# Expert stage of a ViT block: runs of four first and four second layers, and the sum over experts on GpSimd

**Profiler page.** One profiled execution on the slowest core, in us unless ns is written; L12 is line 12 of the kernel. 1 busy time (PEld: TensorE's weight loads), 2 busy tenths in 40 slices (PEclk: granted clock), 3 DMA queues, 4 the chain that ended last, 5 costly groups with the idle time before them and its releaser, 6 DMA issues.

```text
span 861.0 us, 16890 instructions
## 1 busy us (share of the span) xinstructions
PE 827.8 (96%) x5014; PEld 403.9 (47%) x5014; DVE 630.1 (73%) x1427; ACT 506.0 (59%) x1162; POOL 136.8 (16%) x188
## 2 busy tenths in 40 slices
PE   5999999999999999999985999999999999999997
PEld 2455555555555555555553333333333333333332
DVE  1477788878878787787864677777777777777776
ACT  1376666666766766666643555555555555555554
POOL 0122222323223232232312000000000000000000
PEclk9899999999999999999955999999999999999999
DMA  9455455364453554544070366777667876777662
GB/s 359 168 211 205 147 211 189 149 230 163 179 222 139 203 207 145 212 178 162 5 152 5 75 146 146 147 169 153 146 142 148 169 150 144 146 150 169 147 145 65
DMA packets 54144, 137.78 MB, mean 160 GB/s; under 512 B 12256, under 2 KB 49504, under 8 KB 50144
## 3 DMA queue, kind: packets, MB, share of 16 engines
q1 hardware_dynamic: 54112, 137.38, 56.8%
HBM read 130.10 MB, written 7.26 MB: 160 GB/s over the span
## 4 chain that ended last, share of the span: by engine, by line
PE 94%; DVE 3%; ACT 1%; issue 1%; DMA 1%; DVEq 0%; SPq 0%; ACTq 0%
PE psum L488 23%; PE psum L496 22%; PE psum L334 16%; PE psum L384 7%; PE psum L372 6%; PE psum L398 6%; PE psum L442 3%; PE psum L467 3%; PE psum L457 2%; PE psum L419 2%; PE psum L409 1%; PE psum L431 1%; PE psum L420 1%; PE psum L432 1%; DMA xt<-x_in 1%
## 5 line engine op out<-in xcount | busy, mean ns | idle before, releaser
L615 ACT ACTIVATE gelu<-psum,b_full 128x788 f32<-128x788 f32 x256 | 220.9, 913 | 163.5 <-PE psum L488 163.5
L864 DVE SCALAR_TENSOR_TENSOR weighted<-psum,b_sb,wb 128x394 f32<-128x394 f32 x256 | 160.7, 628 | 100.4 <-PE psum L496 87.0
L488 PE MATMUL psum<-x,w_gamma 64*128 64x394 f32 x1024 | 207.0, 523 | 5.3 <-ACT gelu L615 5.0
L496 PE MATMUL psum<-gelu,w_sb 128*64 128x394 f32 x1024 | 198.8, 510 | 0.0
L334 PE MATMUL psum<-xt,tok_w_sb 128*64 128x392 f32 x768 | 156.4, 518 | 6.7 <-DMA xt<-x_in 6.7
L488 PEld LDWEIGHTS psum<-x,w_gamma 64*128 64x128 f32 x1024 | 89.2, 188 | 120.5 <-ACT gelu L615 81.5
L880 DVE TENSOR_TENSOR result<-weighted,result 128x394 f32<-128x394 f32 x224 | 125.4, 560 | 0.1
L496 PEld LDWEIGHTS psum<-gelu,w_sb 128*64 128x64 f32 x1024 | 62.4, 136 | 120.7 <-issue 88.1
L541 ACT ACTIVATE probs<-psum,nmax 99x197 f32<-99x197 f32 x256 | 108.3, 430 | 3.2 <-DVE nmax L748 3.2
L748 DVE TENSOR_REDUCE nmax<-psum 99x2 f32<-99x394 f32 x128 | 69.4, 563 | 50.0 <-PE psum L372 50.0
L917 POOL TENSOR_TENSOR probs<-probs,rsums 99x394 f32<-99x394 f32 x64 | 55.7, 871 | 207.7 <-DVE rsums L753 207.7
(11 more groups left out here) (92 smaller groups left out, 809.2 us busy)
## 6 DMA issues: line engine op xcount, KB each, us to landing
xt<-x_in SPq DMA_DIRECT2D x31, 2352.0 KB, 8.8
wb<-w_rows SPq DMA_DIRECT2D x64, 788.0 KB, 9.6
tokens_out<-result SPq DMA_DIRECT2D x32, 197.0 KB, 8.6
xt<-x_in SPq DMA_DIRECT2D x3, 784.0 KB, 6.4
w_rows<-w_turned SPq DMA_DIRECT2D x48, 16.0 KB, 6.3
h_store<-w_in SPq DMA_DIRECT2D x1, 512.0 KB, 6.1
w_sb<-w_in SPq DMA_DIRECT2D x1, 256.0 KB, 10.7
tok_w_sb<-tok_w_in SPq DMA_DIRECT2D x1, 192.0 KB, 2.3
```

The costliest lines, as they stand in the source:

```text
L488: last = nc.tensor.matmul(z1_banks[e % 2][:, half, 0:T], w1_gamma[a:b, e, :], x2[p][a:b, :], start=True, stop=True)
L496: last = nc.tensor.matmul(y_bank[e % 4][D * half:D * half + D, 0:T], w2_sb[:, e, :], gelu[e % 4][:, half, :], start=True, stop=True)
L615: nc.scalar.activation(gelu[e % 4][:, :, :], z1_banks[e % 2][:, :, 0:T], ACT.Gelu, bias=b1_full[:, e:e + 1]).then_inc(gelu_ready, 1)
L864: nc.vector.scalar_tensor_tensor(weighted[e % 2][:, :], y_bank[e % 4][:, 0:T], b2_sb[:, e:e + 1], wb[p][:, e, :], ALU.add, ALU.mult)\
```

**Old kernel.**

| what | value |
| --- | --- |
| time, median of 3 (lowest to highest) | 861.68 us (857.94 to 862.9) |
| the profiled execution: its own time, its span | 862.83 us, 861.0 us |
| TensorE (PE) busy | 827.8 us, 96% of the span |
| VectorE (DVE) busy | 630.1 us, 73% |
| ScalarE (ACT) busy | 506.0 us, 59% |
| GpSimd (POOL) busy | 136.8 us, 16% |
| PE in 500 to 600 us | 100.00 us busy, granted clock 1.00 |
| VectorE, ScalarE in 500 to 600 us | 73.92 us, 57.16 us busy |
| GpSimd in 500 to 600 us | 4.12 us busy, 8 copies |
| DMA share in 500 to 600 us | 0.72, at 155 GB/s |
| chain that ended last | PE 94% of the span; first layers (L488) 23%, second layers (L496) 22% |

**Reference program.**

```python
h = tok(x, W, b)                      # 128 images, 14x14 patches of 16x16x3 -> 64 features
h = concatenate([cls_tok, h], axis=1) # 197 tokens per image
h = h + attn(layernorm(h), Wq, Wk)
h = h + ffn(layernorm(h), ...)

def ffn(x, gamma, beta, Wr, br, W1, b1, W2, b2):   # E = 8 experts, K = 2, H = 128, D = 64
    xn = (x - mu) * rsqrt(var + EPS) * gamma + beta
    logits = einsum('bsd,de->bse', xn, Wr) + br
    top_vals, top_idx = top_k(logits, K)
    w = softmax(top_vals)             # w_full: w at the two chosen experts, 0 elsewhere
    y = 0
    for e in range(E):
        h = gelu(einsum('bsd,dh->bsh', xn, W1[e]) + b1[e], approximate=False)
        y_e = einsum('bsh,hd->bsd', h, W2[e]) + b2[e]
        y = y + y_e * w_full[..., e, None]
    return y
```

**Patch.** First layers and second layers come in runs of four instead of two. First layers have three pairs of PSUM banks instead of two, second layers two banks instead of four, so the third second layer of a run takes the bank of the first. Every expert has its own gelu buffer, and there are four buffers of weighted outputs instead of two. The additions move from VectorE to GpSimd, with the copy of the next input among them. Buffers of the first stage (`sq*`, `xn`, `z`) now lie where those of the second stage come later.

```diff
@@ -103,9 +103,6 @@
         stat1 = sb("stat1", [P, T])
         stat2 = sb("stat2", [P, T])
 
-        sq1_hi, sq1_lo, sq2_hi, sq2_lo = (sb(name, [P, T], f32r) for name in ("sq1_hi", "sq1_lo", "sq2_hi", "sq2_lo"))
-        xn = [sb(f"xn{p}", [P, T]) for p in range(2)]
-        z = [sb(f"z{p}", [P, T]) for p in range(2)]
         nmax = sb("nmax", [C, 4, 2])
         psums = sb("psums", [C, 4, 2])
         rsums = sb("rsums", [C, 4, 2])
@@ -203,23 +200,28 @@
 
 
         with ExitStack() as early:
-            def sb_early(name, shape):
-                return early.enter_context(nc.sbuf_tensor(name, shape, f32))
+            def sb_early(name, shape, dt=f32):
+                return early.enter_context(nc.sbuf_tensor(name, shape, dt))
 
             xt = [sb_early(f"xt{p}", [P, KC, 2, 2 * PATCHES]) for p in range(2)]
             xnT = [sb_early(f"xnT{p}", [C, 2, 2, P]) for p in range(2)]
             probs = [sb_early(f"probs{b}", [C, 2, N]) for b in range(2)]
             probsT = [sb_early(f"probsT{b}", [C, 2, N]) for b in range(2)]
+            sq1_hi, sq1_lo, sq2_hi, sq2_lo = (
+                sb_early(name, [P, T], f32r) for name in ("sq1_hi", "sq1_lo", "sq2_hi", "sq2_lo"))
+            xn = [sb_early(f"xn{p}", [P, T]) for p in range(2)]
+            z = [sb_early(f"z{p}", [P, T]) for p in range(2)]
 
 
         x2 = [sb(f"x2_{p}", [P, T]) for p in range(2)]
         wb = [sb(f"wb{p}", [P, E, T]) for p in range(2)]
-        gelu = [sb(f"gelu{b}", [P, 2, T]) for b in range(4)]
-        weighted = [sb(f"weighted{b}", [P, T]) for b in range(2)]
+        gelu = [sb(f"gelu{e}", [P, 2, T]) for e in range(E)]
+        weighted = [sb(f"weighted{b}", [P, T]) for b in range(4)]
         result = [sb(f"result{p}", [P, T]) for p in range(2)]
 
-        z1_banks = [psum[:, 0:2, :], psum[:, 2:4, :]]
-        y_bank = banks[4:8]
+        GROUP = E // 2
+        z1_banks = [psum[:, 0:2, :], psum[:, 2:4, :], psum[:, 4:6, :]]
+        y_bank = banks[6:8]
 
         x2_ready = sem("x2_ready")
         z1_done = sem("z1_done")
@@ -482,29 +484,29 @@
                 def first_layer(u, p, e):
                     if e == 0:
                         pe.wait_ge(x2_ready, u + 1)
-                    wait(pe, gelu_ready, E * u + e - 1)
+                    wait(pe, gelu_ready, E * u + (e - 2 if e > 2 else min(e, 1) - 1))
                     for half in range(2):
                         a, b = D * half, D * half + D
-                        last = nc.tensor.matmul(z1_banks[e % 2][:, half, 0:T], w1_gamma[a:b, e, :], x2[p][a:b, :],
+                        last = nc.tensor.matmul(z1_banks[e % 3][:, half, 0:T], w1_gamma[a:b, e, :], x2[p][a:b, :],
                                                 start=True, stop=True)
                     last.then_inc(z1_done, 1)
 
                 def second_layer(u, p, e):
                     pe.wait_ge(gelu_ready, E * u + e + 1)
-                    wait(pe, weighted_ready, E * u + e - 3)
+                    wait(pe, weighted_ready, E * u + e - 1)
                     for half in range(2):
-                        last = nc.tensor.matmul(y_bank[e % 4][D * half:D * half + D, 0:T], w2_sb[:, e, :],
-                                                gelu[e % 4][:, half, :], start=True, stop=True)
+                        last = nc.tensor.matmul(y_bank[e % 2][D * half:D * half + D, 0:T], w2_sb[:, e, :],
+                                                gelu[e][:, half, :], start=True, stop=True)
                     last.then_inc(y_done, 1)
 
                 def quad(u, p, has_next, _):
-                    for e in range(0, E, 2):
-                        for d in range(2):
-                            if e + 2 < E:
-                                first_layer(u, p, e + 2 + d)
+                    for e in range(0, E, GROUP):
+                        for d in range(GROUP):
+                            if e + GROUP < E:
+                                first_layer(u, p, e + GROUP + d)
                             elif has_next:
                                 first_layer(u + 1, 1 - p, d)
-                        for d in range(2):
+                        for d in range(GROUP):
                             second_layer(u, p, e + d)
 
 
@@ -514,8 +516,8 @@
                 pe.wait_ge(h1_ready, NQ)
                 pe.wait_ge(xc2_ready, NQ)
                 pe.wait_ge(expert_weights_loaded, 16 * 3)
-                first_layer(0, 0, 0)
-                first_layer(0, 0, 1)
+                for e in range(GROUP):
+                    first_layer(0, 0, e)
                 quads(pe, quad)
 
             @block.scalar
@@ -611,21 +613,21 @@
 
                 def gelus(u, p, e):
                     act.wait_ge(z1_done, E * u + e + 1)
-                    wait(act, y_done, E * u + e - 3)
-                    nc.scalar.activation(gelu[e % 4][:, :, :], z1_banks[e % 2][:, :, 0:T], ACT.Gelu,
+                    wait(act, y_done, E * u + e - 7)
+                    nc.scalar.activation(gelu[e][:, :, :], z1_banks[e % 3][:, :, 0:T], ACT.Gelu,
                                          bias=b1_full[:, e:e + 1]).then_inc(gelu_ready, 1)
 
                 def quad(u, p, has_next, _):
                     for e in range(E):
-                        if e + 2 < E:
-                            gelus(u, p, e + 2)
+                        if e + GROUP < E:
+                            gelus(u, p, e + GROUP)
                         elif has_next:
-                            gelus(u + 1, 1 - p, e + 2 - E)
+                            gelus(u + 1, 1 - p, e + GROUP - E)
 
                 steps(act, step)
                 act.preload_act_table_set("gelu_and_others")
-                gelus(0, 0, 0)
-                gelus(0, 0, 1)
+                for e in range(GROUP):
+                    gelus(0, 0, e)
                 quads(act, quad)
 
             @block.vector
@@ -860,38 +862,19 @@
                         else:
                             dve.wait_ge(wb_loaded[p], 16 * (u - p) + 32)
                     dve.wait_ge(y_done, E * u + e + 1)
-                    wait(dve, sum_ready, E * u + e - 1)
-                    nc.vector.scalar_tensor_tensor(weighted[e % 2][:, :], y_bank[e % 4][:, 0:T], b2_sb[:, e:e + 1],
+                    wait(dve, sum_ready, E * u + e - 3)
+                    nc.vector.scalar_tensor_tensor(weighted[e % 4][:, :], y_bank[e % 2][:, 0:T], b2_sb[:, e:e + 1],
                                                    wb[p][:, e, :], ALU.add, ALU.mult)\
                         .then_inc(weighted_ready, 1)
 
-                def add_expert(u, p, e):
-                    dve.wait_ge(weighted_ready, 8 * u + e + 1)
-                    if e > 0:
-                        dve.wait_ge(sum_ready, 8 * u + e)
-                        base = result[p][:, :]
-                    else:
-                        if isinstance(u, int):
-                            wait(dve, out_stored[p], 16 * (u // 2))
-                        else:
-                            dve.wait_ge(out_stored[p], 8 * (u - p))
-                        dve.wait_ge(h1_ready, u + 1)
-                        base = h1_store[:, u, :]
-                    nc.vector.tensor_tensor(result[p][:, :], weighted[e % 2][:, :], base, ALU.add).then_inc(sum_ready, 1)
-
-                def quad(u, p, has_next, _):
+                def quad(u, p, *_):
                     for e in range(E):
                         weigh_expert(u, p, e)
-                        if e > 0:
-                            add_expert(u, p, e - 1)
-                        elif not (isinstance(u, int) and u == 0):
-                            add_expert(u - 1, 1 - p, E - 1)
 
                 steps(dve, step, {-1: set_up_attention})
                 for batch in range(BATCHES - 2, BATCHES):
                     turn_weights(batch)
                 quads(dve, quad)
-                add_expert(NQ - 1, 1, E - 1)
 
             @block.gpsimd
             def _(pool):
@@ -938,9 +921,25 @@
                     wait(pool, z1_done, E * (u - 1))
                     nc.gpsimd.tensor_copy(x2[p][:, :], xn2_store[:, u, :]).then_inc(x2_ready, 1)
 
+                def add_expert(u, p, e):
+                    pool.wait_ge(weighted_ready, E * u + e + 1)
+                    if e > 0:
+                        pool.wait_ge(sum_ready, E * u + e)
+                        base = result[p][:, :]
+                    else:
+                        if isinstance(u, int):
+                            wait(pool, out_stored[p], 16 * (u // 2))
+                        else:
+                            pool.wait_ge(out_stored[p], 8 * (u - p))
+                        pool.wait_ge(h1_ready, u + 1)
+                        base = h1_store[:, u, :]
+                    nc.gpsimd.tensor_tensor(result[p][:, :], weighted[e % 4][:, :], base, ALU.add).then_inc(sum_ready, 1)
+
                 def quad(u, p, has_next, has_after_next):
-                    if has_after_next:
-                        fetch(u + 2, p)
```

(4 more changed lines are left out.)

**Predicted.** TensorE was taken to bound the expert stage, without a gap from 500 to 845 us. The sum was 861.7 - 22 (turns) + 18 (stalls) + 2 (tail) = about 860 us, range 847 to 871 us.

**After the run.** The edit cost 1.0% of the run time.

| | before | after |
| --- | --- | --- |
| median | 861.68 us (13 runs, 856.49 to 864.99) | 870.52 us (13 runs, 864.02 to 871.34) |
| ratio to before | | 1.0101, 95% interval 1.0074 to 1.0128 |
| span of the profiled execution | 861.0 us | 867.4 us |
| PE busy in 600 to 700 us | 100.00 us | 96.72 us |
| VectorE, GpSimd busy in 600 to 700 us | 73.41, 4.64 us | 40.96, 70.30 us |

A forecast was written before the change was run, and what follows sets the result against it.

The forecast's parts named there:

- The gain by fewer turns: Expert stage, TensorE: about 64 of 128 turns between first and second layers go, 64 x 0.34 = 22 us gained.
- The stall at the third second layer: TensorE waits until the first weighing frees one of two y banks: 0.28 us once a run, 64 x 0.28 = 18 us.
- After it, no second stall; none at the first layers' banks: Later weighings keep TensorE's pace, 0.63 against 0.665 us; the fourth first layer's bank, free at 1.92 us, is wanted at 2.0.
- GpSimd off the path: GpSimd's eight additions of 1.03 us and a fetch take about 8.9 us of a quad's 11 to 12, delaying nothing.
- The way to end slower that was named: GpSimd's traffic stretches weighings by 0.15 us, y bank waits grow, near 872 us; slower by over 0.5% overall had 0.24.
- The end: The kernel's tail, where eight second layers come together, grows by 1 to 2 us through GpSimd's additions.
- Near 848 us, were the signal quick: If the signal that a y bank is free were quick, nearly the whole gain would stay, near 848 us.

**Why the prediction was wrong.**

The forecast was 860 us: 861.7 us, less 22 for half as many turns between first and second layers, plus 18 for a stall at the third second layer of each run of four, plus 2 at the end. Measured were 870.52 us, slower by 1.0%; that lies just inside the stated range of 847 to 871 us, but on the other side of 861.68.

The main cause: with two second-layer banks, TensorE stalls in every run of four second layers until the first has been weighed, 0.38 us in every second run and 0.47 us in the others (runs of 3.18 and 3.27 us, against 2.80 us when only 32 of 394 columns were weighed). Over 64 runs that is 64 x 0.425 = 27 us. Half as many turns between the layers give back 6.00 - 5.69 = 0.31 us for each four experts, 64 x 0.31 = 20 us. The difference is about 7 us. In the two profiled executions it can be seen directly: from the same point behind the first half quad up to the last four second layers the kernel before takes 852.16 - 480.37 = 371.8 us and the one after 857.33 - 478.36 = 379.0 us, 7.2 us more. That is most of the 8.8 us between the medians 861.68 and 870.52 (8.0 us between executions of like clock).

- **The gain by fewer turns** (22 us predicted, from 0.34 us for two turns): right, 20 us measured; 0.03 us of the 0.34 is lost in each run of four first layers, 2.89 us instead of 2.86. With the weighing cut to 32 columns in 28 of the 32 quads the kernel took 850.25 us, faster than before although the other four quads still had the stalls. The Trainium skill says in "TensorEngine Tiling (Array Packing)", Key Properties, that a change of tiling mode drains TensorE; the first layers here use 64 rows by 128 columns and the second 128 by 64, and the trace agrees with a cost at each turn, 0.31 to 0.34 us for two. No run separates a drain from other causes of that cost.
- **The stall at the third second layer** (0.28 us, range 0.23 to 0.4, 18 us): the right mechanism, too small. This is the step that failed. It was put at 0.28 us and measured 0.38 and 0.47 us; 27 us in place of 18 turn a gain of about 4 us into a loss of 7. Two things had been left out.

  The first is the way from the end of the weighing to the next matmuls. The weighing is over at 1.57 us, the third expert's weights are loaded at 1.68 us and its matmuls begin at 1.71 us, 0.38 us after the 1.33 us at which they could; the prediction had 0.05 us for what takes about 0.15. With the weighing cut to 32 columns the load began at 1.30 us and the run lost nothing, so it is 1.68 - 1.30 = 0.38 us late. The Trainium skill says in "TensorE: Matmul & The Clock Gate", Step-by-step, that TensorE pulls weight loads ahead of matmuls in flight; the trace agrees where the wait ahead of the load is already over (1.04 us after the start, in the last run of the kernel before), and shows none of it where the wait is still open.

  The second is that the first weighing of a quad begins 0.08 to 0.09 us later than the fifth in the 28 quads of the loop (1.02 against 0.93 or 0.94 us; outside the loop it is 0.05 to 0.09 us); the rows used had only the earlier kind. That delay, harmless in the kernel before, reached the path when the banks became two, and costs 28 x 0.09 = 2.5 us in the loop. A wait for the spread weights had been suspected, but with that wait moved into idle time the kernel took 870.75 us and the delay stayed in the loop. In its place the trace has 0.04 us of an instruction of VectorE's queue for its wait for the sum, and 0.04 us of issue behind it, which the fifth weighing has not; no run tested that.
- **After it, no second stall; none at the first layers' banks**: right. The second pair of second layers takes 606.56 - 605.09 = 1.47 us up to the turn, as two did before, and four first layers take 2.89 us.
- **GpSimd off the path**: right. With the sum on GpSimd but runs of two and four second-layer banks the kernel took 863.57 us, 1.0014 of before. The way to end slower that was named, near 872 us by weighings stretched by 0.15 us by GpSimd's traffic, did not happen: they take 628 ns before and after. That 870.52 us is near 872 is luck. The Trainium skill has in the "GPSIMD Engine Reference", Specifications, that GpSimd and VectorE share SBUF interfaces and contend where a VectorE instruction has two SBUF inputs; the weighing reads one of its two wide inputs from PSUM, and 628 ns in both traces agree with no contention.
- **The end** (1 to 2 us, 2 in the sum): too large. From the start of the last four second layers to the last sum it is 7.28 us after and 6.33 us before, 0.95 us more. Left out was the beginning of the stage, which gave more back than that: behind the first half quad, the kernel after is at 478.36 us where the one before has done the same work at 480.37 us, 2.0 us less, 0.7 us of it from the first stage.
- **Near 848 us, were the signal quick**: this does not follow from the prediction's own terms. With the bank free at 1.56 us and wanted at 1.33, 0.23 us are left even without a signal, 64 x 0.23 = 15 us, so about 857 us.

That the wait is the cause is shown by the response: a weighing 0.21 us shorter made the run of second layers 0.20 us shorter, and the whole kernel 870.52 - 859.24 = 11.3 us, about 56 x 0.20; a weighing 0.38 us shorter made the run 0.38 us shorter and the kernel 20.3 us. With the sum back on VectorE, where an addition stands between two weighings, the kernel took 890.2 us.

**What to carry to other kernels.**

Fewer turns between two shapes of matmul are worth what a long run and a short one differ by, but a longer run needs as many output banks as hold out until the reader has freed the first: count from the run's start to the first output's readers' end, add the signal and the exposed weight load, and compare with when TensorE comes back to that bank. Here that is 0.94 + 0.63 + 0.12 + 0.03 = about 1.71 us against 1.33 us for two banks; by this count three would do, for the fourth second layer can begin at 2.0 us at the earliest. But beside three pairs of first-layer banks only two of the eight are left, and no run had runs of four with three or more, so a kernel that keeps the gain and weighs everything is not shown. When a buffer count goes from ample to exact, every small delay of its reader, harmless before, can go onto the path; take the latest case of the reader from the trace and not the usual one. Work moved off the reader's engine is worth much only there: here it was worth nothing with four banks and about 20 us with two.

**What the runs showed of the hardware.**

- Back-to-back operations of VectorE overlap in the trace: with weighings of 0.63 us and additions of 0.56 us in turn, a weighing begins 1.02 us after the one before it, not 1.19 (the kernel with runs of four and the sum on VectorE).
- The weighing does not get shorter in proportion to its columns: 394 take 0.63 us, 197 take 0.42 us, 32 take 0.25 us.
- A wait ahead of a matmul also holds back its weight load: between the end of the weighing and that load lie 0.11 to 0.12 us, with weighings of 0.63, 0.42 and 0.25 us alike. A load held back to 1.30 us after the start of the run cost nothing, and every later one lengthened the run by its lateness.
- The move of 128x394 float32 additions to GpSimd (1026 ns each there, 560 ns on VectorE) left the weighings beside them at 628 ns.
- Between the end of the awaited matmuls and the first weighing of a quad the chain has an instruction of VectorE's queue of 0.04 us (the wait for the sum, L95) and 0.04 us of issue; ahead of the fifth weighing of the quad, which begins 0.08 to 0.09 us sooner, they are absent.
